# Routed-expert tiles one attention step later, and the combining of their rows re-ordered at the end of a fused layer

## The chip, the cores and the metric

The kernel runs on one core of a Trainium2 chip, in one launch. The metric is the device time of that launch in microseconds. The traces name the engines PE (TensorE), DVE (VectorE), ACT (ScalarE), POOL (GpSimd) and SP (SyncE, which only issues DMAs here).

## The reference, cut to what matters

```python
xn  = layernorm(x)                                   # x: 2 x 512 x 256
out = x + attention(xn) + moe(xn)
# attention: 16 heads of 128, causal, biases on q, k, v and output
q = (xn @ w_q + b_q); k = (xn @ w_k + b_k); v = (xn @ w_v + b_v)
attn = softmax(mask(q @ k.T / sqrt(128))) @ v
attention = attn @ w_o + b_o
# moe: one shared expert (704 wide) times a sigmoid gate, and 60 experts
# (176 wide), of which each of the 1024 tokens goes to its best 4
shared = (silu(g) * u) @ se_down * sigmoid(xn @ shared_gate)
weights, sel = top_k(softmax(xn @ gate_w.T), 4)
sparse = sum over the 4 of weights * ((silu(x @ w1_e) * (x @ w3_e)) @ w2_e)
```

## The kernel before, in words

Every product that needs float32 accuracy is done in three passes (`three`, L534): each operand is split into a high part (rounded to the fast format, a copy) and a low part (the rest, a subtraction). The copies out of PSUM are ScalarE's, the subtractions VectorE's; weights are split by ScalarE and POOL.

A **prologue** does the layer norm, the shared expert and the routing. Routing gives each token four places in a list of 91 tiles of 128 rows, each tile of one expert. POOL then writes the normalized tokens to `x_slots` in HBM with 32 indirect DMAs (`scatter`, L471 to L476), which can start only when `x_slots` has been zeroed (L324).

Then come **33 steps**, u = 0 to 32 (`step` of each engine; `run_steps`, L1407). Step u holds work of three attention units (a unit is one head of one batch; there are 32): it projects queries and keys of unit u+1 and scores them, transposes and applies the weights of unit u, projects a quarter of the values for unit u+2, and multiplies unit u-1 by `w_o`. The attention part of a step on PE is, in order: `project` of the queries, `project` of the keys, `transposes`, `output` in two halves, `scores`, `project_values`, `weigh`. Between these parts the step carries four expert tiles (`PER_STEP`): tile i = 16 n + s, with s = 4 j - 4 for step u = 4 n + j, so tiles 0 to 90 lie in steps 1 to 23 (`in_mixed(u)`: u < `MIXED_END` = 24); steps 0 and 24 to 32 have none. The transposes of the tokens of the first tiles (`turn_tokens`, L748) belong to the step ahead of the first tile step: there they wait for `ld_xt`, the load of `x_t` from `x_slots`, which waits for the whole scatter (L344). ScalarE waits for the scatter in the same step, in `up_high` of tile 0 (L963).

Each engine works through its own instruction stream in order. A step's parts meet over semaphores; those that matter here are:

- `project` of the keys writes the PSUM bank that `weigh` has filled, so it waits for `a_ot`: `attended` (L1251) has split the weighted values into a high part (L1256, VectorE) and a low part (L1258, VectorE).
- `project` of the queries waits for `a_vs`, the low part of the values (`values_low`, L1234), which waits for ScalarE's copy of them (`values_high`, L915). In ScalarE's stream that copy stands behind the first two exponentials (`exps`, L902), and these wait for VectorE's maxima.
- The first half of `output` waits for `a_qs`, its second half and the `scores` for `a_ks`: the low parts of queries and keys of unit u+1 (`low_with_bias`, L1216, VectorE).

A tile's result goes to `y_slots` in HBM. Once all tiles are stored, the rows are **combined**: for each group t of 128 tokens (eight of them) POOL fetches four blocks of rows with indirect DMAs (`fetch`, L496; one buffer `got[:, j]` for each of the four) and VectorE adds them, weighted, to `acc` (`combine`, L1278). `fetch(t, j)` waits until `combine` of t-1 has used buffer j. In the kernel before, group t is combined in step 24 + t, behind `values_low` and ahead of `attended`.

PE and the others run steps 0 to 3 as straight code, steps 4 to 19 as a loop of four passes, and steps 20 to 32 as straight code; POOL has all its steps as straight code.

Of the kernel before, what the change touches and what calls it, by code (L numbers as in the profile page):

```python
# [19 lines left out]
ACT = mybir.ActivationFunctionType  # L20
# [18 lines left out]
RING = 8  # L39
SPLITS = 4  # L40
PER_STEP = 4
MIXED_END = 24
ZERO_PARTS = 16
WARM_UP = 12
ROUND = 1.5 * 2 ** 23
# [37 lines left out]
def exists(index, count):  # L83
    return not isinstance(index, int) or 0 <= index < count
# [12 lines left out]
def round_of(n, s):  # L97

    return 2 * n + s // RING


def in_mixed(u):
    return not isinstance(u, int) or u < MIXED_END


def layer_kernel(nc, x, w_qk, w_v, w_o, b_v, b_o, gates, se_up, se_down, w_up, w_down, out):
    with ExitStack() as ctx:
# [168 lines left out]
            sem("a_" + n) for n in ("s", "mx", "max", "exp", "tp", "pth", "pt", "pv", "oth", "ot"))  # L276
        a_rs, a_out, a_acc, pad_rdy = sem("a_rs"), sem("a_out"), sem("a_acc"), sem("pad_rdy")

        block = ctx.enter_context(nc.Block())

        @block.sync
        def _(sp):
# [79 lines left out]

            def step(u, j, n):
                for m in range(PER_STEP):
                    cycle(n, 4 * j - 4 + m)
                if j == 3 and exists(n + 2, NH // 2):
                    load_qk(0, n + 2)
                    load_v(n + 2)
                if j == 0 and exists(n + 1, NH // 2):
                    load_qk(1, n + 1)  # L370
                if j == 1 and exists(n + 1, NH // 2):
                    load_o(0, n + 1)
                if j == 2 and exists(n + 1, NH // 2):
                    load_o(1, n + 1)
# [13 lines left out]
        def _(pool):  # L388
# [113 lines left out]
                    in_offset=bass.IndirectOffsetOnAxis(ap=slot[:, j, t:t + 1], axis=0)).then_inc(fetched[j], 16)  # L502

            def step(u, j, n):
                s = 4 * j - 4
                if j == 2 and exists(n + 1, NH // 2):
                    split_values(n + 1)
                    split_query_key(n + 1, 0)
                if j == 3 and exists(n + 1, NH // 2):
                    split_query_key(n + 1, 1)  # L510
                if j == 0 and 0 < n < NH // 2:
                    split_output(n, 0)
                if j == 1 and n > 0:
                    split_output(n, 1)
                for m in range(PER_STEP):
                    up_low(n, s + m + 3)
                    down_low(n, s + m + 2)
                if isinstance(u, int) and u == MIXED_END:

                    pool.wait_ge(e_up, TILES)  # L520
                    for k in range(RING // 2):
                        pool.wait_ge(y_st[k], 16 * ((TILES - 1 - 2 * k) // RING + 1))
                    for j_ in range(TOPK):
                        fetch(0, j_)
                if isinstance(u, int) and MIXED_END <= u < MIXED_END + TT - 1:
                    for j_ in range(TOPK):
                        fetch(u - MIXED_END + 1, j_)

            for u in range(UNITS + 1):
                step(u, u % 4, u // 4)  # L530
# [2 lines left out]
        def _(pe):  # L533
# [227 lines left out]
                turn_tokens(n, s + 2)  # L761

            def step(u, j, n):
                s = 4 * j - 4
                following, before, now = exists(u + 1, UNITS), exists(u - 1, UNITS), exists(u, UNITS)
                j1, n1 = (j + 1) % 4, n + (j == 3)
                j0, n0 = (j - 1) % 4, n - (j == 0)
                if following:
                    project(u + 1, j1, n1, 0)
                tile_up(n, s)  # L770
                if following:
                    project(u + 1, j1, n1, 1)
                tile_down(n, s - 1)
                if now:
                    transposes(u, 0)
                turns(n, s)
                if now:
                    transposes(u, 1)
                    transposes(u, 2)
                tile_up(n, s + 1)  # L780
                if before:
                    output(u - 1, j0, n0, 0)
                tile_down(n, s)
                if before:
                    output(u - 1, j0, n0, 1)
                turns(n, s + 1)
                if following:
                    scores(u + 1, (0, 1))
                tile_up(n, s + 2)
                if following:  # L790
                    scores(u + 1, (2,))
                tile_down(n, s + 1)
                if following:
                    scores(u + 1, (3,))
                turns(n, s + 2)
                if exists(u + 2, UNITS):
                    if due(u):
                        pe.wait_ge(a_acc, 2 * u - 1)
                    else:
                        pe.wait_ge(a_qs, 2)  # L800
                    project_values(1 - j // 2, j % 2, n + j // 2, G0)
                tile_up(n, s + 3)
                if now:
                    weigh(u, j, (0, 1))
                tile_down(n, s + 2)
                if now:
                    weigh(u, j, (2, 3))
                turns(n, s + 3)
# [34 lines left out]
        def _(act):  # L843
# [79 lines left out]
            def weights_high(u, m):  # L923
# [4 lines left out]
                act.wait_ge(a_tp, 3 * u + 1 + m)  # L928
                act.activation(probT_r[:, HI, to:to + cols], banks[bank][:, 0:cols], ACT.Copy).then_inc(a_pth, 1)  # L929

            def tanh(n, s):
                i = tile_of(n, s)
                if exists(i, TILES):
                    act.wait_ge(e_h, i + 1)
                    if due(i - 1):
                        act.wait_ge(e_hid, i - 1)
                    act.activation(sil[:, s % 2, :], banks[H_BANK][:, 0:I], ACT.Tanh, scale=0.5).then_inc(e_th, 1)
# [46 lines left out]
                    act.activation(y_sb[:, k, :], banks[Y_BANK][:, (s % 2) * D:(s % 2 + 1) * D], ACT.Copy).then_inc(e_yc, 1)  # L984

            def step(u, j, n):
                s = 4 * j - 4
                following, now = exists(u + 1, UNITS), exists(u, UNITS)
                j1 = (j + 1) % 4
                if following:  # L990
# [23 lines left out]
                down_high(n, s + 4)  # L1014
                hidden_high(n, s + 2)
                tokens_high(n, s + 4)
                if following:
                    exps(u + 1, (j + 1) % 2, (0, 1))
                if exists(u + 2, UNITS):
                    values_high(u + 2, 1 - j // 2, j % 2, G0)  # L1020
                tanh(n, s + 3)
                if following:
                    exps(u + 1, (j + 1) % 2, (2,))
                up_high(n, s + 6)
                result(n, s + 2)
                if following:
# [42 lines left out]
        def _(dve):  # L1069
# [181 lines left out]
            def attended(u):  # L1251

                dve.wait_ge(a_pv, u + 1)
                if due(u):
                    dve.wait_ge(a_out, 2 * u)
                dve.tensor_copy(oT_r[:, HI, :], banks[G1][:, :]).then_inc(a_oth, 1)  # L1256
                dve.wait_ge(a_oth, u + 1)
                dve.tensor_tensor(oT_r[:, LO, :], banks[G1][:, :], value(oT_r[:, HI, :]), ALU.subtract).then_inc(a_ot, 1)  # L1258

            def add_output(u, j, g):  # L1260
                if g == 0:
                    dve.wait_ge(a_rs, u + 1)
                    if due(u):
                        dve.wait_ge(a_acc, 2 * u)
                    else:
                        dve.wait_ge(bias_add, TT)
                    if isinstance(u, int) and u >= MIXED_END:
                        dve.wait_ge(combined, TOPK * (u - MIXED_END + 1))
                dve.wait_ge(a_out, 2 * u + 1 + g)
                for m in range(2):  # L1270
                    q = 2 * g + m
                    to = acc[:, (j // 2) * QT + q, :]
                    ins = dve.scalar_tensor_tensor(out=to, in0=banks[(G0, G1)[g]][:, m * D:(m + 1) * D],  # L1273
                                                   scalar=rsum[:, j % 2, q:q + 1], in1=to,
                                                   op0=ALU.mult, op1=ALU.add)
                ins.then_inc(a_acc, 1)

            def combine(u, t):  # L1278

                dve.wait_ge(a_acc, 2 * u)  # L1280
                for j in range(TOPK):
                    if j:
                        dve.wait_ge(combined, TOPK * t + j)
# [31 lines left out]
                                      ALU.subtract).then_inc(e_xT, 1)  # L1315

            def step(u, j, n):
                s = 4 * j - 4
                following, before, now = exists(u + 1, UNITS), exists(u - 1, UNITS), exists(u, UNITS)
                j1, j0 = (j + 1) % 4, (j - 1) % 4  # L1320
                if following:
                    low_with_bias(u + 1, j1, 0)
                hidden(n, s)
                if following:
                    low_with_bias(u + 1, j1, 1)
# [21 lines left out]
                tokens_low(n, s + 4)  # L1347
                if exists(u + 2, UNITS):
                    values_low(u + 2, 1 - j // 2, j % 2, G0)
                if isinstance(u, int) and MIXED_END <= u < MIXED_END + TT:  # L1350
                    combine(u, u - MIXED_END)
                hidden(n, s + 3)
                if now:
                    attended(u)
                hidden_low(n, s + 3)
                tokens_low(n, s + 5)

            shared_hidden(0)
            softmax()
# [46 lines left out]

def run_steps(eng, step):  # L1407

    for u in range(4):
        step(u, u % 4, u // 4)  # L1410
    with eng.Fori(1, 5) as n:
        for j in range(4):
            step(n * 4 + j, j, n)
    for u in range(20, UNITS + 1):
        step(u, u % 4, u // 4)
# [40 lines left out]
```

## Time and profile before

| what | us |
|---|---|
| median of 3 runs | 683.47 (682.04 to 687.16) |
| the profiled execution: its own time | 683.72 |
| its span in the profile | 682.0 |
| PE busy in the span | 623.2 (91%) |
| DVE busy | 479.4 (70%) |
| ACT busy | 416.7 (61%) |
| POOL busy | 415.1 (61%) |

The span is what the trace covers; the execution's own time is 1.72 us longer. PE's busy time is that of pipelined matmuls whose ends are modelled, so a busy PE can still be slower than its best. A line such as L536 is the helper `three`, from which most matmuls are issued, so matmuls are told apart by their operands. In a timeline, the bracket at the end of a row is the idle time of that engine just before the row, and what ended it.

### The profile page before, as it was taken

What the parts mean: (1) busy time and instruction counts of PE and PEld (TensorE: products, weight loads), DVE (VectorE), ACT (ScalarE), POOL (GpSimd) and SP (SyncE); (2) the same over time, 40 slices, a digit from 0 to 9 for tenths busy, and PEclk for the clock granted to TensorE, in tenths of its full rate; (3) what the DMA queues carried; (4) which work ended last, traced back from release to release, by engine and by line L of the source; (5) the groups of instructions that cost most, each with busy time, mean ns of one, the idle gap of its engine ahead of it and who ended that gap; (6) DMA issues with size and microseconds to landing.
All of it is one profiled execution on the core that took longest, in us unless ns stands there. A gap on an engine that the chain in (4) does not pass through costs nothing.

```text
span 682.0 us, 14265 instructions
## 1 busy us (share of the span) xinstructions
PE 623.2 (91%) x4189; PEld 561.1 (82%) x4189; DVE 479.4 (70%) x1121; ACT 416.7 (61%) x1046; POOL 415.1 (61%) x372
## 2 busy tenths in 40 slices
PE   7789872999999999999999999999999999887884
PEld 4578762999999998999989998999999998776774
DVE  6369660777777776767777776777777776767777
ACT  4533322778777776877677777777778774343432
POOL 3660776687666766677656875667776762344422
PEclk9889995999999999999999999999999999999999
DMA  4999935555655565555655556556655113111112
GB/s 170 269 357 326 298 110 172 179 159 169 198 179 173 175 191 165 167 178 171 193 179 166 168 160 185 186 165 180 188 178 162 40 39 94 55 31 48 47 37 87
DMA packets 73538, 109.00 MB, mean 160 GB/s; under 512 B 6401, under 2 KB 48321, under 8 KB 73481
## 3 DMA queue, kind: packets, MB, share of 16 engines
q1 hardware_dynamic: 70409, 99.97, 48.0%
q0 software_dynamic: 3072, 8.39, 3.9%
q8 instruction: 21, 0.34, 0.2%
q14 instruction: 36, 0.29, 0.1%
HBM read 79.24 MB, written 29.10 MB: 159 GB/s over the span
## 4 chain that ended last, share of the span: by engine, by line
PE 65%; DVE 10%; SPq 8%; issue 5%; POOL 5%; ACT 3%; DMA 2%; ACTq 0%; DVEq 0%
PE bank L536 55%; POOL x_slots L474 5%; SPq L324 4%; PE bank L669 3%; PE bank L744 3%; PE bank L755 3%; DVE acc L1273 2%; SPq L292 2%; DVE probT_r L1244 2%; DVE nmax L1227 2%; DMA x_slots<-zeros 2%; DVE acc L1285 1%; ACT prob L910 1%; PE bank L653 1%; DVE oT_r L1258 1%
## 5 line engine op out<-in xcount | busy, mean ns | idle before, releaser
L486 POOL TENSOR_TENSOR wup_r<-wup,wup_r 128x704 fp32r<-128x704 f32 x91 | 154.7, 1701 | 102.0 <-ACT wup_r L965 102.0
L493 POOL TENSOR_TENSOR wdn_r<-wdn,wdn_r 88x512 fp32r<-88x512 f32 x91 | 117.6, 1292 | 33.4 <-ACT wdn_r L973 33.3
L536 PE MATMUL bank<-xnT_r,wqk_r 128*128 128x512 f32 x384 | 103.1, 404 | 16.1 <-DVE oT_r L1258 10.1
L536 PE MATMUL bank<-wup_r,xT_r 128*128 128x352 f32 x546 | 106.0, 329 | 0.0
L910 ACT ACTIVATE prob<-bank,nmaxs 128x128 f32<-128x128 f32 (+3 forms) x128 | 67.1, 529 | 49.5 <-DVE nmaxs L1232 49.5
L536 PEld LDWEIGHTS bank<-xnT_r,wqk_r 128*128 128x128 f32 x384 | 68.5, 188 | 32.2 <-issue 19.4
L536 PEld LDWEIGHTS bank<-wup_r,xT_r 128*128 128x128 f32 x546 | 88.1, 189 | 2.2
L536 PE MATMUL bank<-wdn_r,hT_r 88*128 88x256 f32 x546 | 81.9, 286 | 0.0
L965 ACT ACTIVATE wup_r<-wup 128x704 fp32r<-128x704 f32 x91 | 72.5, 798 | 15.1 <-issue 15.1
L536 PE MATMUL bank<-kT_r,qT_r 128*128 128x256 f32 (+2 forms) x384 | 78.8, 333 | 1.2 <-DVE probT_r L1244 1.2
L536 PEld LDWEIGHTS bank<-wdn_r,hT_r 88*128 88x128 f32 x546 | 74.6, 190 | 2.1
L536 PE MATMUL bank<-probT_r,v_r 128*128 128x256 f32 (+2 forms) x384 | 71.5, 325 | 2.0 <-DVE acc L1273 2.0
L500 POOL DMA_INDIRECT got<-y_slots,slot x32 | 31.4, 980 | 63.9 <-DVE acc L1285 49.1
L1227 DVE TENSOR_REDUCE nmax<-bank 128x1 f32<-128x128 f32 (+3 forms) x128 | 58.0, 482 | 13.2 <-PE bank L653 13.1
L536 PEld LDWEIGHTS bank<-probT_r,v_r 128*128 128x128 f32 x384 | 60.1, 190 | 6.5 <-issue 2.2
L1244 DVE TENSOR_TENSOR probT_r<-bank,probT_r 128x512 fp32r<-128x512 f32 (+1 forms) x96 | 53.6, 593 | 14.5 <-ACT probT_r L929 14.5
L984 ACT ACTIVATE y_sb<-bank 128x256 f32<-128x256 f32 x91 | 35.0, 384 | 41.6 <-PE bank L536 40.9
L536 PEld LDWEIGHTS bank<-kT_r,qT_r 128*128 128x128 f32 x384 | 57.3, 190 | 2.7 <-issue 1.4
L536 PE MATMUL bank<-wo_r,oT_r 128*128 128x256 f32 x384 | 55.7, 285 | 1.5 <-DVE oT_r L1258 1.5
L973 ACT ACTIVATE wdn_r<-wdn 88x512 fp32r<-88x512 f32 x91 | 56.5, 621 | 0.0
L536 PE MATMUL bank<-wv_r,xnT_r 128*128 128x256 f32 x384 | 54.5, 292 | 0.0
L1273 DVE SCALAR_TENSOR_TENSOR acc<-bank,rsum,acc 128x256 f32<-128x256 f32 x128 | 52.7, 474 | 1.2 <-PE bank L536 1.2
(146 smaller groups left out, 1183.4 us busy)
## 6 DMA issues: line engine op xcount, KB each, us to landing
wup<-w_up SPq DMA_DIRECT2D x91, 352.0 KB, 3.5
wdn<-w_down SPq DMA_DIRECT2D x91, 176.0 KB
x_t<-x_slots SPq DMA_DIRECT2D x45, 256.0 KB, 2.7
y_slots<-y_sb SPq DMA_DIRECT2D x45, 256.0 KB, 2.4
x_slots<-zeros SPq DMA_DIRECT2D x11, 768.0 KB, 8.0
wqk_in<-w_qk SPq DMA_DIRECT2D x16, 257.0 KB, 2.9
x_slots<-zeros SPq DMA_DIRECT2D x5, 640.0 KB, 8.1
wv_in<-w_v SPq DMA_DIRECT2D x8, 256.0 KB, 3.2
```

The costliest lines, as they stand in the source:

```text
L474: pool.indirect_dma_start(out=x_slots[:, :], out_offset=bass.IndirectOffsetOnAxis(ap=slot[:, j, t:t + 1], axis=0), in_=xn[:, t, :], in_off ...
L486: pool.tensor_tensor(wup_r[:, LO, s % SPLITS, :], wup[:, s % RING, :], value(wup_r[:, HI, s % SPLITS, :]), ALU.subtract).then_inc(e_up, 1)
L493: pool.tensor_tensor(wdn_r[:, LO, s % SPLITS, :], wdn[:, s % RING, :], value(wdn_r[:, HI, s % SPLITS, :]), ALU.subtract).then_inc(e_dn, 1)
L500: pool.indirect_dma_start(out=got[:, j, :], out_offset=None, in_=y_slots[:, :], in_offset=bass.IndirectOffsetOnAxis(ap=slot[:, j, t:t + 1] ...
L536: ins = pe.matmul(out_, stationary(a), moving(b), start=first and m == 0, stop=last and m == 2)
L910: ins = act.activation(prob[:, P_AT[q]:P_AT[q] + keys], banks[S_BANKS[bank]][:, at:at + keys], ACT.Exp, bias=nmaxs[:, b, q:q + 1], scale=S ...
L965: act.activation(wup_r[:, HI, s % SPLITS, :], wup[:, s % RING, :], ACT.Copy).then_inc(e_uph, 1)
L973: act.activation(wdn_r[:, HI, s % SPLITS, :], wdn[:, s % RING, :], ACT.Copy).then_inc(e_dnh, 1)
L984: act.activation(y_sb[:, k, :], banks[Y_BANK][:, (s % 2) * D:(s % 2 + 1) * D], ACT.Copy).then_inc(e_yc, 1)
L1227: ins = dve.tensor_reduce(nmax[:, b, q:q + 1], banks[S_BANKS[bank]][:, at:at + (q + 1) * P], AX.X, ALU.max, negate=True)
L1244: dve.tensor_tensor(probT_r[:, LO, to:to + cols], banks[bank][:, 0:cols], value(probT_r[:, HI, to:to + cols]), ALU.subtract).then_inc(a_pt, 1)
L1273: ins = dve.scalar_tensor_tensor(out=to, in0=banks[(G0, G1)[g]][:, m * D:(m + 1) * D], scalar=rsum[:, j % 2, q:q + 1], in1=to, op0=ALU.mul ...
```

## The change

Five things:

- Tiles start in step 2 (`FIRST_STEP`) instead of 1, and end in step 24 (`MIXED_END` = 25) instead of 23. All engines take their tile numbers from the new offset.
- Combining is done as `COMBINED_AT` says: groups 0 and 1 in step 26, 2 and 3 in step 27, and 4, 5, 6, 7 in steps 28, 29, 30, 31. The first group of a step stands at the head of VectorE's step, between the low parts of the queries and of the keys; the second group stands at the step's end. POOL's first fetch is issued in step 25, and each combined group is followed by the fetch of the next.
- In steps from 25 on, ScalarE copies the values ahead of the first exponentials instead of behind them.
- In these steps ScalarE makes the weighted values' high part (`attended_high`, between the third and the last exponential); VectorE makes only the low part.
- Steps 0 to 7 are straight code, and the loop has three passes (steps 8 to 19).

```diff
+FIRST_STEP = 2
+MIXED_END = 25
+COMBINED_AT = {26: (0, 1), 27: (2, 3), 28: (4,), 29: (5,), 30: (6,), 31: (7,)}
...
-                s = 4 * j - 4
+                s = 4 * (j - FIRST_STEP)
...
         @block.gpsimd  (step)
-                if isinstance(u, int) and MIXED_END <= u < MIXED_END + TT - 1:
-                    for j_ in range(TOPK):
-                        fetch(u - MIXED_END + 1, j_)
+                for t in COMBINED_AT.get(u, ()):
+                    if t + 1 < TT:
+                        for j_ in range(TOPK):
+                            fetch(t + 1, j_)
...
         @block.scalar
+            def attended_high(u):
+                act.wait_ge(a_pv, u + 1)
+                act.wait_ge(a_out, 2 * u)
+                act.activation(oT_r[:, HI, :], banks[G1][:, :], ACT.Copy).then_inc(a_oth_act, 1)
...
+                if not in_mixed(u) and exists(u + 2, UNITS):
+                    values_high(u + 2, 1 - j // 2, j % 2, G0)
                 if following:
                     exps(u + 1, (j + 1) % 2, (0, 1))
-                if exists(u + 2, UNITS):
+                if in_mixed(u) and exists(u + 2, UNITS):
                     values_high(u + 2, 1 - j // 2, j % 2, G0)
                 tanh(n, s + 3)
                 if following:
                     exps(u + 1, (j + 1) % 2, (2,))
+                if now and not in_mixed(u):
+                    attended_high(u)
...
         @block.vector
-                dve.tensor_copy(oT_r[:, HI, :], banks[G1][:, :]).then_inc(a_oth, 1)
-                dve.wait_ge(a_oth, u + 1)
+                if in_mixed(u):
+                    dve.tensor_copy(oT_r[:, HI, :], banks[G1][:, :]).then_inc(a_oth, 1)
+                    dve.wait_ge(a_oth, u + 1)
+                else:
+                    dve.wait_ge(a_oth_act, u - MIXED_END + 1)
...
                 if following:
                     low_with_bias(u + 1, j1, 0)
+                if isinstance(u, int) and u in COMBINED_AT:
+                    combine(COMBINED_AT[u][0], u - 1)
                 hidden(n, s)
                 if following:
                     low_with_bias(u + 1, j1, 1)
...
-                if isinstance(u, int) and MIXED_END <= u < MIXED_END + TT:
-                    combine(u, u - MIXED_END)
                 hidden(n, s + 3)
                 if now:
                     attended(u)
                 hidden_low(n, s + 3)
                 tokens_low(n, s + 5)
+                if isinstance(u, int):
+                    for t in COMBINED_AT.get(u, ())[1:]:
+                        combine(t, u)
...
 def run_steps(eng, step):
-    for u in range(4):
+    for u in range(8):
         step(u, u % 4, u // 4)
-    with eng.Fori(1, 5) as n:
+    with eng.Fori(2, 5) as n:
```

## Rows read from the trace of the kernel before

**Rows 1.** The page: PE's busy time, and the costliest group of POOL.

```profile
PE 623.2 (91%) x4189; PEld 561.1 (82%) x4189; DVE 479.4 (70%) x1121; ACT 416.7 (61%) x1046; POOL 415.1 (61%) x372
...
L486 POOL TENSOR_TENSOR wup_r<-wup,wup_r 128x704 fp32r<-128x704 f32 x91 | 154.7, 1701 | 102.0 <-ACT wup_r L965 102.0
```

**Rows 2.** Timeline of step 0: start us, us, engine, line, operation, [idle before].

```profile
92.11 3.03 PE L536 MATMUL bank<-xnT_r,wqk_r 128*128 128x512 f32 x12 [1.50 <-DVE v_r L1237]
...
99.66 0.23 PE L653 MATMUL bank<-maskb,identb 128*128 128x128 bf16 x1
...
109.70 0.97 POOL L474 DMA_INDIRECT x_slots<-xn,slot  x1 [0.30 <-issue]
...
115.11 0.69 PE L755 MATMUL bank<-ident,x_t 128*128 128x128 f32 x2 [15.22 <-DMA x_t<-x_slots]
```

**Rows 3.** Chain that ended last, tile steps: the same piece of successive steps (start, us).

```profile
153.71 5.05 PE bank L536 x36
...
173.25 5.05 PE bank L536 x36
...
232.39 5.05 PE bank L536 x36
...
252.07 4.34 PE bank L536 x30
...
272.93 5.05 PE bank L536 x36
```

**Rows 4.** Timeline of PE: the queries' projection, first of steps 24, 26, 27.

```profile
573.15 1.55 PE L536 MATMUL bank<-xnT_r,wqk_r 128*128 128x512 f32 x6
...
599.13 1.63 PE L536 MATMUL bank<-xnT_r,wqk_r 128*128 128x512 f32 x6 [0.61 <-DVE v_r L1237]
...
612.89 1.64 PE L536 MATMUL bank<-xnT_r,wqk_r 128*128 128x512 f32 x6 [0.61 <-DVE v_r L1237]
```

**Rows 5.** Timeline of steps 26 and 27, around the boundary at 612.89.

```profile
605.21 1.30 POOL L435 TENSOR_TENSOR wv_r<-wv_in,wv_r 128x512 fp32r<-128x512 f32 x1
...
610.19 2.09 PE L536 MATMUL bank<-probT_r,v_r 128*128 128x512 f32 x12
...
611.42 0.60 ACT L920 ACTIVATE v_r<-bank 128x512 fp32r<-128x512 f32 x1
...
612.66 2.04 DVE L1285 SCALAR_TENSOR_TENSOR acc<-got,top,acc 128x256 f32<-128x256 f32 x4
...
613.41 1.11 POOL L500 DMA_INDIRECT got<-y_slots,slot  x1 [4.86 <-DVE acc L1285]
...
614.62 0.68 DVE L1256 CAST oT_r<-bank 128x512 fp32r<-128x512 f32 x1
614.63 0.69 ACT L896 ACTIVATE qT_r<-bank,bias_qk 128x512 fp32r<-128x512 f32 x1 [1.38 <-PE bank L536]
...
616.18 1.65 PE L536 MATMUL bank<-xnT_r,wqk_r 128*128 128x512 f32 x6 [1.64 <-DVE oT_r L1258]
...
618.58 0.75 DVE L1219 SCALAR_TENSOR_TENSOR kT_r<-bank,bias_qk,kT_r 128x512 fp32r<-128x512 f32 x1 [1.89 <-ACT kT_r L900]
618.67 1.70 PE L536 MATMUL bank<-wo_r,oT_r 128*128 128x256 f32 x12
```

**Rows 6.** The fetches of `got` (L500): from issue to landing.

```profile
DMA to landing us min/median/max: 2.7/2.8/3.8
```

**Rows 7.** Timeline of PE, prologue: a pause and the work behind it.

```profile
29.64 10.11 PE L536 MATMUL bank<-xnT_r,seup_r 128*118 128x512 f32 x36 [4.10 <-DVE s_hid_sb L1201]
```

**Rows 8.** Stretches of 2 us there: PE, PEld, DVE, ACT, POOL busy; granted clock; DMA.

```profile
28.00:30.00 2.00, 0.36 (x1) 0.40 (x2) 1.20 (x6) 1.49 (x4) 2.00 (x3) 0.92 0.85 268
30.00:32.00 2.00, 2.00 (x6) 1.44 (x6) 0.47 (x4) 0.94 (x3) 1.92 (x3) 0.50 1.09 371
32.00:34.00 2.00, 2.00 (x8) 1.52 (x7) 1.37 (x9) 0.65 (x2) 1.75 (x2) 0.73 1.09 381
```

**Rows 9.** Timeline of step 31: the weights' low part, the last of its kind.

```profile
669.20 1.62 DVE L1244 TENSOR_TENSOR probT_r<-bank,probT_r 128x512 fp32r<-128x512 f32 x3 [0.39 <-ACT probT_r L929]
```

More of the change, by code:

```diff
@@ L41 @@
 PER_STEP = 4
-MIXED_END = 24
+FIRST_STEP = 2
+MIXED_END = 25
+COMBINED_AT = {26: (0, 1), 27: (2, 3), 28: (4,), 29: (5,), 30: (6,), 31: (7,)}
 ZERO_PARTS = 16
@@ L99, in round_of, with combined_before @@
     return 2 * n + s // RING
+def combined_before(u):
+    if not isinstance(u, int):
+        return 0
+    return sum(len(ts) for step, ts in COMBINED_AT.items() if step < u) + (1 if u in COMBINED_AT else 0)
 def in_mixed(u):
@@ L277, in layer_kernel @@
         a_rs, a_out, a_acc, pad_rdy = sem("a_rs"), sem("a_out"), sem("a_acc"), sem("pad_rdy")
+        a_oth_act = sem("a_oth_act")
         block = ctx.enter_context(nc.Block())
@@ L364, in step @@
                 for m in range(PER_STEP):
-                    cycle(n, 4 * j - 4 + m)
+                    cycle(n, 4 * (j - FIRST_STEP) + m)
                 if j == 3 and exists(n + 2, NH // 2):
@@ L763, in step @@
             def step(u, j, n):
-                s = 4 * j - 4
+                s = 4 * (j - FIRST_STEP)
                 following, before, now = exists(u + 1, UNITS), exists(u - 1, UNITS), exists(u, UNITS)
@@ L986, in step @@
             def step(u, j, n):
-                s = 4 * j - 4
+                s = 4 * (j - FIRST_STEP)
                 following, now = exists(u + 1, UNITS), exists(u, UNITS)
@@ L1266, in add_output @@
                         dve.wait_ge(bias_add, TT)
-                    if isinstance(u, int) and u >= MIXED_END:
-                        dve.wait_ge(combined, TOPK * (u - MIXED_END + 1))
+                    if combined_before(u + 1):
+                        dve.wait_ge(combined, TOPK * combined_before(u + 1))
                 dve.wait_ge(a_out, 2 * u + 1 + g)
@@ L1276, in add_output, with combine @@
                 ins.then_inc(a_acc, 1)
-            def combine(u, t):
-                dve.wait_ge(a_acc, 2 * u)
+            def combine(t, units):
+                dve.wait_ge(a_acc, 2 * units)
                 for j in range(TOPK):
@@ L1317, in step @@
             def step(u, j, n):
-                s = 4 * j - 4
+                s = 4 * (j - FIRST_STEP)
                 following, before, now = exists(u + 1, UNITS), exists(u - 1, UNITS), exists(u, UNITS)
```

## The prediction

> **What bounds the kernel now.** I read the page first: TensorE is busy 91% of the span and no other engine is above 70% [rows 1], so time is to be won only where TensorE stands, or where another engine makes its step longer. The timeline shows two such places. The first is the head. Step 0 begins on TensorE at 92.11 and its last score is done at 99.66 + 0.23 = 99.89; then TensorE stands 15.22 us, until the first tokens' tile has come back from `x_slots` [rows 2]. The last of the 32 scatters is issued by POOL at 109.70, and each takes 0.97 + 0.30 = 1.27 us; what TensorE does has no part in that chain. The second place is the tail without tiles. There the queries' projections of two successive steps start 13.76 us apart (599.13, 612.89) [rows 4], and in each of these steps TensorE stands twice: 0.61 us before the queries (it waits for the values' low part) and 1.64 us before the keys (it waits for the weighted values' low part, which stands behind the combining on VectorE) [rows 4, 5]. Without these waits a step would take 13.76 - 0.61 - 1.64 = 11.5 us. The first step of the tail, 24, took (612.89 - 573.15) - 2 x 13.76 = 12.2 us: combining came behind its queries, so its next step bore the long wait.
>
> The chain of waits through the tile steps shows the third thing: the same piece returns after 19.54 us in straight code (153.71, 173.25), after 19.68 us inside the loop (232.39, 252.07), and after 20.86 us across a jump back (252.07, 272.93) [rows 3].
>
> **Head.** Tiles one step later means that step 0 and the attention part of step 1 need nothing from the scatter; the first instruction that does is the turning of tile 0's tokens, now at the end of step 1's scores. From 99.89 to that point lies one step without tiles: 99.89 + 13.76 = 113.65 at the old pace, 111.5 at TensorE's own. Both are before 115.11, so the first tile step starts when it did and one attention step is done by then. The number of steps stays 33, so the tail has one step less: **-13.76 us**. If TensorE's clock holds over the remaining pause of 1.5 to 3.6 us, up to 1.7 more is won at the head; I take nothing (below).
>
> What else moves there: POOL now meets a values' and a query-key split in the first tile step, ahead of the low parts of tile 3. These are two subtractions (the longest 1.30 us [rows 5]) and three copies that I bound by the same row: 6.5 us at most. POOL stands 102 us in all ahead of such low parts, waiting for ScalarE, that is 4.4 us in each of 23 tile steps [rows 1], and the ring holds tiles in advance; so I take zero, at worst 2 us once. SP issues one `w_o` load earlier, ahead of tile 8's weights: no wait on it is open. ScalarE and POOL still wait for the scatter in the step ahead of the tiles, and behind that wait stand the same instructions as before. Zero.
>
> **Loop.** One jump back less saves 20.86 - 19.68 = 1.18 us, and four steps leave the loop for straight code, 4 x 0.14 = 0.56: **-1.7 us** (bounds: 0, since longer straight code could cost fetches that no row shows, and 1.7).
>
> **Tail, steps without combining or with one group.** With the values copied ahead of the exponentials the low part is ready about 1 us earlier than at present: the copy began at 611.42, though TensorE had been past the values since the weighing's start at 610.19 and needed some 0.2 us for their last matmul to end [rows 5]. That is more than the 0.61 TensorE waited. The high part of the weighted values, 0.68 on VectorE, becomes one copy of 0.60 on ScalarE, and the combining of 2.04 us no longer stands ahead of it: the low part is ready 0.1 + 0.60 + 0.69, about 1.5 us, behind the weighing's end, and the keys' turn comes only 1.5 us after the queries' start. Both waits go. Step 25 then takes 11.5 instead of 12.2: **-0.7 us**.
>
> The combining, however, now stands between the low parts of queries and keys. Count from the start of the queries: their last matmul ends at 1.64, ScalarE copies until 2.4 (0.69), VectorE subtracts until 3.2 (0.75), combines until 5.2 (2.04) and makes the keys' low part until 5.95 (0.75) [rows 4, 5]. The second half of the output product and the scores wait for that; without it they would go at about 4.9 (before, 619.47 - 616.18 = 3.3 us behind the keys' start, worked out below), so a new wait of about 1.1 us replaces the two old ones. Before, that second half began at 618.67 + 0.80 = 619.47, and the next queries could have begun at 612.89 + 13.76 - 0.61 = 626.04, so 6.5 us follow. A step with one group at its head takes 6.0 + 6.5 = 12.5 us. Steps 26 and 29: 2 x (12.5 - 13.76) = **-2.6 us**.
>
> **Tail, the pairs.** Group 1 stands at the end of step 26, group 2 at the head of step 27, with only the queries' low part between them; likewise 3 and 4. Group 2's rows can be fetched only as group 1's buffers come free. Group 1 starts about 1.5 us into step 27 (behind the low part above). POOL's first fetch starts 613.41 - 612.66 = 0.75 us behind the start of combining [rows 5], at 2.25, and the others follow about every 1.3 us (0.97 + 0.30; the first is 1.11), at 3.6, 4.9 and 6.2. A landing takes 2.8 us from its issue [rows 6], so the fourth block is there at 9.0, the combining ends at 9.5, the keys' low part at 10.3. The step takes 10.3 + 6.5 = 16.8 us, and so does step 28: 2 x (16.8 - 13.76) = **+6.0 us**. With every fourth landing at the slowest of 3.8 it is 8.0.
>
> In each of these two steps TensorE stands from 4.9 to 10.3, 5.4 us. The trace has a pause of 4.10 us, in the prologue [rows 7]: the granted clock fell to half with it, and over the 6 us around its end it was 0.92, 0.50 and 0.73 [rows 8], which is 2 x (0.08 + 0.50 + 0.27) = 1.7 us of full clock lost. The pauses of 1.64 show no such loss. 5.4 lies beyond the 4.10, so I take 1.7 for each: **+3.4 us** (bounds 0 and 5). For the head's pause, up to 3.6, the nearest row is also the 4.10, and before the change the clock had fallen there too: no difference.
>
> The Trainium skill ("TensorE: Matmul & The Clock Gate", section "Why this matters for your kernels") asks that TensorE have no gaps beyond about 3 us between bursts of matmuls, since the clock drops to half behind them. That rule speaks against the pairs, and for a head pause of 3.6 us it leaves the sum as it stands; if the pause were nearer to 1.5 us, the sum by the rule would be 1.7 us lower.
>
> **Tail, the end.** In steps 30 and 31 the copy on ScalarE stands ahead of the last exponentials (+0.6), and group 7 (2.04) now stands ahead of the weights' low part, where VectorE had only 0.39 us idle [rows 9]; the quicker start of step 30 (the wait of 1.64 is gone) gives part back. My working by the same counting gives **+0.9 us** (bounds -0.5 and 2).
>
> **Sum.** -13.8 - 1.7 - 0.7 - 2.6 + 6.0 + 3.4 + 0.9 = -8.5 us on the span of 682.0, so 673.5; with the 1.72 us that lie around the span, 675.3. The profiled execution took 683.72, 0.25 above the median of 683.47, so no further correction; the ratio is 0.988.
>
> **The rivals.**
> 1. The clock holds over the 5.4 us pauses: +3.4 falls away, 671.9; with the clock also held at the head, 670.2. For it: two pauses in a dense tail. Against it: the 4.10 us pause.
> 2. The fetches land late in the pairs (3.8 us, and POOL's issue is slower next to four at once): +2 to +4, 677 to 679. For it: the longest landing is 3.8; against it: the median is 2.8.
> 3. The head wait isn't filled, because something in step 0 or 1 still needs the scatter: the 13.76 is lost, 689.1, inside 1% of before. I find no such wait in the streams; the one hidden risk is that the scatter slows under the new work beside it.
> 4. Slower: the fetch chain stays late. Group 5 is fetched in step 28 behind group 4 and POOL's `w_o` split, the last landing about 15 us into a step of 16.8 (18.5 at half clock), and needed 3.2 us into step 29: 5 to 6.7 us of slack. If POOL comes later than that, steps 29, 30 and 31 too have the long wait: 3 x (4.3 + 1.7) = +18, 693.3. Nothing in the profile says that POOL would be so late; beyond 6.7 us it decides.
>
> **How the numbers follow.** My forecast (both pauses at half clock) has 0.50, rival 1 has 0.24, rival 2 has 0.13, rival 3 has 0.07, rival 4 has 0.06. A measurement of this kernel can tell about 1% from no change, so "faster" means below 676.6, and "slower" above 690.3. Of the forecast about 0.42 lies below 676.6, all of rival 1, little of rival 2: 0.66 faster. Rivals 2 and 3 and the rest of the forecast: 0.27 the same. Slower 0.07. The range leaves out rivals 3 and 4 and the far end of the bounds: 669 to 680.
>
> **What would show it.** Head: the pause in front of the first token turning shrinks from 15.22 us to under 4, still at about 115, with the first tile step where it was. Loop: two jumps back, not three. Tail: the queries' starts 12.5 apart in step 26 and 29, 16.8 to 18.5 in 27 and 28; in these two TensorE waits about 5 us for the keys' low part, VectorE stands inside the combining waiting for `got`, and the granted clock dips to half behind it. The prediction is wrong if the first tile step starts later than 115, if the steps 27 and 28 are as short as 26, or if other steps have the long wait too.

## The result and the profile after

The changed kernel takes 672.91 us (median, 672.29 to 674.29) against 683.97 for the kernel before on the same chip: a ratio of 0.984, 95% interval 0.9805 to 0.9873. That is faster by more than 1%, and 2.4 us below the forecast of 675.3. The profiled execution took 673.29; its span is 671.5, against 682.0.

The page of the changed kernel, to be read against [rows 1]: busy time, and TensorE's granted clock in 40 slices.

```profile
PE 630.9 (94%) x4189; PEld 568.9 (85%) x4189; DVE 478.1 (71%) x1114; ACT 421.3 (63%) x1053; POOL 414.3 (62%) x372
...
PEclk8799999999999999999999999999999999999898
```

TensorE issues the same 4189 matmuls, in a span 10.5 us shorter, and is still busy 7.7 us longer than before, because matmuls at half clock take longer. Of these, 2.5 us lie in the prologue (80.1 busy up to step 0 against 77.6, at a mean granted clock of 0.93 against 0.96); most of the rest lies in steps 27 and 28 and at the end, where the last digits of the clock row dip.

The head, against [rows 2] (PE's timeline; the bracket is the idle time before a row):

```profile
91.10 3.05 PE L549 MATMUL bank<-xnT_r,wqk_r 128*128 128x512 f32 x12 [1.50 <-DVE v_r L1259]
...
102.20 3.35 PE L549 MATMUL bank<-xnT_r,wqk_r 128*128 128x512 f32 x12
...
113.86 0.44 PE L768 MATMUL bank<-ident,x_t 128*128 128x128 f32 x2 [3.49 <-DMA x_t<-x_slots]
```

The step that begins at 102.20 now lies in the old pause, which has shrunk from 15.22 us to 3.49; the first tokens still arrive when the scatter lets them, at 113.86.

The chain through the tile steps, against [rows 3] (start, us; the jump back lies between the first two rows):

```profile
309.42 5.05 PE bank L549 x36
...
329.20 5.05 PE bank L549 x36
...
348.88 5.05 PE bank L549 x36
```

A step in the loop takes 19.68 as before, but a jump back now takes 329.20 - 309.42 = 19.78, where it took 20.62 to 20.86.

The tail, against [rows 4]: the first matmuls of steps 26 to 30, the second half of the output product in steps 26 to 28, the last transposes and the last weighing.

```profile
580.02 1.56 PE L549 MATMUL bank<-xnT_r,wqk_r 128*128 128x512 f32 x6
...
585.83 0.98 PE L549 MATMUL bank<-wo_r,oT_r 128*128 128x256 f32 x6 [0.60 <-DVE kT_r L1241]
...
592.33 1.56 PE L549 MATMUL bank<-xnT_r,wqk_r 128*128 128x512 f32 x6
...
602.57 1.65 PE L549 MATMUL bank<-wo_r,oT_r 128*128 128x256 f32 x6 [4.92 <-DVE kT_r L1241]
...
610.49 1.56 PE L549 MATMUL bank<-xnT_r,wqk_r 128*128 128x512 f32 x6
...
620.71 1.65 PE L549 MATMUL bank<-wo_r,oT_r 128*128 128x256 f32 x6 [4.90 <-DVE kT_r L1241]
...
629.69 1.56 PE L549 MATMUL bank<-xnT_r,wqk_r 128*128 128x512 f32 x6
...
642.00 1.56 PE L549 MATMUL bank<-xnT_r,wqk_r 128*128 128x512 f32 x6
...
655.48 1.31 PE L682 MATMUL bank<-ident,prob 128*128 128x128 f32 x10 [2.26 <-ACT prob L923]
...
660.84 3.52 PE L549 MATMUL bank<-probT_r,v_r 128*128 128x512 f32 x12 [2.62 <-DVE acc L1298]
```

A step with one group takes 12.31 us (580.02 to 592.33, and 629.69 to 642.00); the steps with a second group before them take 18.16 and 19.20, and in both TensorE waits 4.9 us for the keys' low part. What that part waits for is seen in VectorE's and POOL's timeline of step 27, against [rows 5]:

```profile
593.86 2.04 DVE L1310 SCALAR_TENSOR_TENSOR acc<-got,top,acc 128x256 f32<-128x256 f32 x4
594.60 1.07 POOL L512 DMA_INDIRECT got<-y_slots,slot  x1 [5.92 <-DVE acc L1310]
...
598.48 0.94 POOL L512 DMA_INDIRECT got<-y_slots,slot  x1 [0.30 <-issue]
...
601.37 0.48 DVE L1310 SCALAR_TENSOR_TENSOR acc<-got,top,acc 128x256 f32<-128x256 f32 x1 [0.82 <-DMA got<-y_slots,slot]
601.77 0.75 DVE L1241 SCALAR_TENSOR_TENSOR kT_r<-bank,bias_qk,kT_r 128x512 fp32r<-128x512 f32 x1
```

Group 1 stands at the end of VectorE's step 26, which falls into TensorE's step 27. It is combined at 593.86, and only then can POOL refill its buffers: four fetches from 594.60 to 598.48, a landing 2.9 us behind the last, and the keys' low part behind that. The clock in stretches of 2 us (the columns are those of [rows 8]):

```profile
602.00:604.00 2.00, 1.43 (x6) 1.43 (x7) 2.00 (x5) 0.00 (x0) 1.66 (x2) 0.59 0.23 61
604.00:606.00 2.00, 2.00 (x11) 1.91 (x10) 1.90 (x8) 0.00 (x0) 1.43 (x2) 0.56 0.35 82
...
622.00:624.00 2.00, 2.00 (x10) 1.91 (x10) 1.89 (x7) 0.00 (x0) 1.69 (x3) 0.50 0.42 117
624.00:626.00 2.00, 2.00 (x7) 1.24 (x6) 1.10 (x3) 0.00 (x0) 0.82 (x2) 0.50 0.23 66
...
662.00:664.00 2.00, 2.00 (x10) 1.90 (x9) 0.00 (x0) 0.00 (x0) 0.00 (x0) 0.55 0.03 8
```

Behind both 4.9 us pauses the mean granted clock is 0.50 to 0.59, so for most of these stretches it is at the lower of its two levels (1.2 of 2.4 GHz), and so it is in the last weighing (0.55).

Where the 10.5 us came from, between the same marks of the two traces: up to the first tokens' arrival 1.25 (115.11 to 113.86); the 21 tile steps between the marks of the chain 3.35 (415.95 to 412.60); from the first queries behind the last tile to the end 5.92 (108.85 to 102.93). Nothing makes the 1.25 the change's: that moment lies at 114.29 to 115.11 in the three kernels without the shift and at 113.86 to 116.69 in the seven with it, and step 0 itself begins anywhere between 90.2 and 93.6.

### The profile page after: what moved, and what is told of

Read it like the earlier page. It is cut to its first block, busy times and chain, and to the rows that moved or that the text cites. A ratio compares the mean times of both kernels' runs of the same rounds, so it can differ in the third digit from the quotient of the medians.

```text
span 671.5 us, 14095 instructions
## 1 busy us (share of the span) xinstructions
PE 630.9 (94%) x4189; PEld 568.9 (85%) x4189; DVE 478.1 (71%) x1114; ACT 421.3 (63%) x1053; POOL 414.3 (62%) x372
## 4 chain that ended last, share of the span: by engine, by line
PE 73%; SPq 8%; POOL 5%; DVE 4%; issue 3%; DMA 3%; ACT 2%; DVEq 0%; ACTq 0%; POOLq 0%
PE bank L549 62%; SPq L336 5%; POOL x_slots L486 5%; PE bank L682 4%; PE bank L757 3%; PE bank L768 3%; SPq L304 2%; DMA x_slots<-zeros 2%; DVE acc L1310 1%; PE bank L666 1%; DVE probT_r L1266 1%; DMA got<-y_slots,slot 1%; SPq L330 1%; POOL got L512 1%; DVE acc L1298 1%
## 5 line engine op out<-in xcount | busy, mean ns | idle before, releaser
L549 PE MATMUL bank<-kT_r,qT_r 128*128 128x256 f32 (+2 forms) x384 | 81.4, 341 | 1.2 <-DVE probT_r L1266 1.2
L549 PE MATMUL bank<-probT_r,v_r 128*128 128x256 f32 (+2 forms) x384 | 73.2, 331 | 2.6 <-DVE acc L1298 2.6
L549 PE MATMUL bank<-wo_r,oT_r 128*128 128x256 f32 x384 | 58.2, 290 | 13.1 <-DVE kT_r L1241 11.6
L549 PEld LDWEIGHTS bank<-probT_r,v_r 128*128 128x128 f32 x384 | 61.5, 194 | 7.3 <-issue 2.8
L549 PEld LDWEIGHTS bank<-wo_r,oT_r 128*128 128x128 f32 x384 | 52.1, 195 | 14.5 <-DVE kT_r L1241 12.6
L549 PEld LDWEIGHTS bank<-kT_r,qT_r 128*128 128x128 f32 x384 | 59.6, 197 | 2.8 <-issue 1.4
```

Of the source, the lines that this page charges most:

```text
L549: ins = pe.matmul(out_, stationary(a), moving(b), start=first and m == 0, stop=last and m == 2)
```

## The experiments

The theory was that of the prediction: the shift fills the head and saves one step; the new order of the tail's copies and combining shortens each of its steps; and most of the step is paid back in the two steps where a second group is combined behind buffers that are only just free, with the clock on top. Its rivals: that the loop's new form does most of it; that ScalarE's copies do; that in the pairs the clock costs nothing; and that it is VectorE's load, not the fetches, that makes the pairs long.

**The loop alone.** The kernel before, with only the steps 4 to 7 taken out of the loop.

```diff
-    for u in range(4):
+    for u in range(8):
-    with eng.Fori(1, 5) as n:
+    with eng.Fori(2, 5) as n:
```

> The kernel before with eight straight steps and three passes of the loop; nothing else changed. Theory A (a jump back costs 1.18 us and each step in the loop 0.14, as forecast): 1.7 us less, about 682. Theory B (the loop's cost as a whole goes, as the changed kernel's tile steps show, 21 of them in 412.6 instead of 416.0 us): 3.4 us less, about 680.5, and no step boundary of more than 19.9 us.

Ratio 0.9987 (0.9973 to 1.0002): no difference that can be told from none, at most 1.8 us of 684. That excludes the 3.4 us of theory B and leaves the 1.7 us of theory A possible. Of the loop, the chain of waits (a jump back between the first two rows) and ScalarE's copy of the queries show:

```profile
330.13 4.34 PE bank L536 x30
...
350.31 5.05 PE bank L536 x36
...
369.99 5.05 PE bank L536 x36
```

```profile
its engine sat idle before it (us, times) until:
  PE bank L536: 24.3, 30
  issue: 3.8, 2
```

A jump back costs 20.18 - 19.68 = 0.5 here (0.6 at the other one), and ScalarE stands 1.9 us at each with nothing to wait for. In the changed kernel this idle time does not occur at all, and the jump costs 0.1. The 21 tile steps take 413.28 us in this trace, 2.7 less than before, so most of the changed kernel's 3.35 comes with the loop's new form; of the change's 10.5 us it is the smaller part. The profiled execution was the quickest of this kernel's twelve (680.76; median 683.11), so its rows are on the low side.

**The tail's new order without the shift.** The changed kernel with tiles from step 1 again, one group in each of the steps 25 to 30 and the last two in step 31, so that no pair stands in front of the keys.

```diff
-FIRST_STEP = 2
-MIXED_END = 25
-COMBINED_AT = {26: (0, 1), 27: (2, 3), 28: (4,), 29: (5,), 30: (6,), 31: (7,)}
+FIRST_STEP = 1
+MIXED_END = 24
+COMBINED_AT = {25: (0,), 26: (1,), 27: (2,), 28: (3,), 29: (4,), 30: (5,), 31: (6, 7)}
```

> The changed kernel with its tiles back in steps 1 to 23, and one group combined at the head of each of the steps 25 to 30, the last two in step 31. Theory A (the shift buys one step at the head, and the pairs that it forces cost nearly as much in the tail): the pause at the head is 15 us again, no step of the tail is longer than 12.5 us, and the time is about that of the changed kernel, 673 to 675. Theory B (the shift brings all of the gain, and the new order of the tail nothing): 684 to 686.

675.08 us, ratio 0.9886 (0.9855 to 0.9917). PE's timeline: the first tokens, and the keys' low part in one of the five equal steps.

```profile
115.08 0.69 PE L768 MATMUL bank<-ident,x_t 128*128 128x128 f32 x2 [13.71 <-DMA x_t<-x_slots]
...
606.72 1.56 PE L549 MATMUL bank<-xnT_r,wqk_r 128*128 128x512 f32 x6
...
612.53 0.98 PE L549 MATMUL bank<-wo_r,oT_r 128*128 128x256 f32 x6 [0.59 <-DVE kT_r L1241]
...
619.03 1.56 PE L549 MATMUL bank<-xnT_r,wqk_r 128*128 128x512 f32 x6
```

The head's pause is back at 13.71 us, and every step of the tail but the first takes 12.30. The new order alone is worth 1.1%, and the change as a whole only 2 to 3 us more, which the two intervals hardly tell apart, though it has a step less.

**The shift without the new order.** The kernel before with tiles in steps 2 to 24 and the same loop as the changed kernel; group t is combined in step 25 + t as before, and the last two both in step 31.

```diff
-MIXED_END = 24
+MIXED_END = 25
-                s = 4 * j - 4
+                s = 4 * (j - 2)
...
+                if isinstance(u, int) and u == UNITS - 1:
+                    combine(u - 1, TT - 2)
```

> The kernel before with its tiles in steps 2 to 24 and the shorter loop, everything else in the old order: one group behind the values' low part in steps 25 to 30, the sixth at the head of step 31 and the seventh where it was. Theory A (the head's pause is filled and no pair makes a pause): steps of 13.76 us in the tail, one fewer; 13.8 and 3.4 us less than before and 1 to 3 more at the end, 668 to 670, faster than the changed kernel. Theory B (the gain comes from the new order of the tail): 680 or more.

671.87 us, ratio 0.9822 (0.9792 to 0.9852). PE's timeline: the first tokens, two steps of the tail, the last weighing.

```profile
115.12 0.69 PE L755 MATMUL bank<-ident,x_t 128*128 128x128 f32 x2 [2.26 <-DMA x_t<-x_slots]
...
595.88 1.64 PE L536 MATMUL bank<-xnT_r,wqk_r 128*128 128x512 f32 x6 [0.61 <-DVE v_r L1237]
...
609.63 1.64 PE L536 MATMUL bank<-xnT_r,wqk_r 128*128 128x512 f32 x6 [0.61 <-DVE v_r L1237]
...
660.05 3.86 PE L536 MATMUL bank<-probT_r,v_r 128*128 128x512 f32 x12 [6.51 <-DVE acc L1273]
```

The shift works by itself: the pause is 2.26 us, the tail's steps keep their 13.75 with both old waits, and the jumps back cost 0.1 here too. It loses some 6 us at the end (from step 30's queries on 34.0 us, before 27.9), where 1 to 3 were expected: VectorE combines two groups ahead of the last weighing, which waits 6.51 us for them and then takes 3.86 instead of 2.18, at a granted clock of 0.50. So each half of the change brings 8 to 13 us alone, and both together no more than the shift alone: the pairs use up the rest.

**Two sets of fetch buffers.** The changed kernel, with `got` twice as large and groups fetched two ahead.

```diff
-        got = sb1("got", [P, TOPK, D])
+        got = sb1("got", [P, 2 * TOPK, D])
...
-                    if t + 1 < TT:
+                    if t + 2 < TT:
                         for j_ in range(TOPK):
-                            fetch(t + 1, j_)
+                            fetch(t + 2, j_)
```

> The changed kernel with two sets of the four buffers that the fetches fill, so that a group's fetch waits for the group before the last. Theory A (steps 27 and 28 wait for rows that can't be fetched before the buffers come free): these steps fall from 18.2 and 19.2 us to about 13.2 (two groups of 2.04 on VectorE ahead of the keys' low part), TensorE's pause there from 4.9 to about 1.7, the granted clock stays at 1.00, and the time is about 662. Theory B (VectorE's own work or POOL sets these steps): 669 or more, with pauses of 3 us or more left.

666.91 us, ratio 0.9739 (0.9711 to 0.9766), some 6 us below the changed kernel, though not the 662 of theory A. PE, VectorE and POOL in the timeline:

```profile
585.83 3.21 DVE L1312 SCALAR_TENSOR_TENSOR acc<-got,top,acc 128x256 f32<-128x256 f32 x4
...
586.38 1.35 POOL L447 TENSOR_TENSOR wqk_r<-wqk_in,wqk_r 128x512 fp32r<-128x512 f32 x1
...
601.95 2.04 DVE L1312 SCALAR_TENSOR_TENSOR acc<-got,top,acc 128x256 f32<-128x256 f32 x4
...
604.71 0.98 PE L550 MATMUL bank<-wo_r,oT_r 128*128 128x256 f32 x6 [1.58 <-DVE kT_r L1242]
```

The combining in the pairs is 2.04 without a gap, TensorE's wait falls from 4.9 to 1.58, and steps 27 and 28 take 13.4 each. So it was the one set of buffers, and the fetches behind it, that made the pairs long; VectorE's own load of two groups costs the 1.1 us above 12.3. Step 26 became longer (15.02), which is part of what theory A missed: its combining took 3.21 with POOL's split of weights running beside it, and the clock fell behind TensorE's wait of 1.78.

**The pause filled.** The changed kernel, with 38 matmuls whose result nothing reads between the halves of the output product in steps 27 and 28: the waits stay, and TensorE does not stand.

```diff
                 tile_down(n, s)
+                if isinstance(u, int) and u in FILLED:
+                    for _ in range(FILL):
+                        pe.matmul(banks[S_BANKS[2]][:, 0:2 * P], identb[:, :], ...)
```

> The changed kernel with 38 matmuls of 128x256 more between the two halves of the output product in steps 27 and 28, about 4.8 us of work on TensorE whose result nothing reads. Theory A (the clock, which falls to half behind the pauses of 4.9 us, makes these steps 1.7 and 2.7 us longer): the granted clock stays at 1.00 there, the steps take 16.5 us each instead of 18.2 and 19.2, and the time is about 4 us less than the changed kernel's, 668 to 669. Theory B (the fetches and VectorE set these steps, the clock costs nothing on the path): both steps as before, 673.

671.29 us, ratio 0.9811 (0.9784 to 0.9837). The timeline of steps 27 and 28, PE and the last fetch of step 27:

```profile
594.01 1.56 PE L550 MATMUL bank<-xnT_r,wqk_r 128*128 128x512 f32 x6
...
600.18 0.94 POOL L513 DMA_INDIRECT got<-y_slots,slot  x1 [0.30 <-issue]
...
604.05 0.48 DVE L1315 SCALAR_TENSOR_TENSOR acc<-got,top,acc 128x256 f32<-128x256 f32 x1 [1.83 <-DMA got<-y_slots,slot]
...
605.25 0.98 PE L550 MATMUL bank<-wo_r,oT_r 128*128 128x256 f32 x6 [1.74 <-DVE kT_r L1246]
...
611.75 1.56 PE L550 MATMUL bank<-xnT_r,wqk_r 128*128 128x512 f32 x6
...
622.02 0.98 PE L550 MATMUL bank<-wo_r,oT_r 128*128 128x256 f32 x6 [0.78 <-DVE kT_r L1246]
...
628.51 1.56 PE L550 MATMUL bank<-xnT_r,wqk_r 128*128 128x512 f32 x6
```

The clock stays full, and from the second half of the output to the next queries both steps take 6.50 (605.25 to 611.75, 622.02 to 628.51). In the changed kernel these stretches take 7.92 and 8.98. So the clock costs 1.4 and 2.5 us there, 3.9 together. Step 28 is now 16.76. Step 27 gains only 0.4 of its 1.4, because the low part came 1.0 later: the last block was added 3.9 us behind its issue (600.18 to 604.05), a landing as slow as the slowest of [rows 6]. From step 25's queries to the end this trace is 2.8 us shorter (100.2 against 102.9), but its first tokens arrived 1.5 later. The time, 671.29 where theory A had 668 to 669, has the right sign and is too near to the scatter of the runs to tell more; that the clock is the price is shown by the two stretches.

**The weighted values' high part back on VectorE.** The changed kernel without `attended_high`.

```diff
-                if now and not in_mixed(u):
-                    attended_high(u)
```

> The changed kernel with the weighted values' high part back on VectorE in all steps. Theory A (once combining is gone from ahead of it, the copy costs the same on either engine, 0.68 or 0.60, and on ScalarE it holds up the last exponentials): every step of the tail within 0.2 us of the changed kernel's, the end 0.5 to 2 us shorter, 671 to 673. Theory B (ScalarE's copy is what lets the keys go early): TensorE waits 0.6 us or more ahead of the keys in every step from 26 on, 675 or more.

673.56 us, ratio 0.984 (0.9817 to 0.9862): the same as the changed kernel. The keys' wait is 0.20 in all steps in both. That wait went because the combining moved, and ScalarE's copy has no part in it; the first step of the old tail, with no combining ahead of its keys, waited 0.21 too. The end is 28.6 instead of 29.5 us, as theory A had it, which the time is too coarse to show. One row tells something else: the last weighing is slow here too, behind a shorter pause.

```profile
661.12 3.51 PE L549 MATMUL bank<-probT_r,v_r 128*128 128x512 f32 x12 [2.21 <-DVE acc L1293]
```

**The values copied late again.** The changed kernel, with `values_high` behind the first two exponentials in every step.

```diff
-                if not in_mixed(u) and exists(u + 2, UNITS):
-                    values_high(u + 2, 1 - j // 2, j % 2, G0)
                 if following:
                     exps(u + 1, (j + 1) % 2, (0, 1))
-                if in_mixed(u) and exists(u + 2, UNITS):
+                if exists(u + 2, UNITS):
```

> The changed kernel with the values copied behind the first two exponentials again. Theory A (the copy is late by these exponentials, and the next queries wait for it): 0.6 us of waiting ahead of the queries in each of five steps, 3 us more, 675 to 677. Theory B (the combining at the head of the step hides it): the same steps, 673.

676.45 us, ratio 0.9882 (0.9856 to 0.9908), some 3 us above the changed kernel. The wait ahead of the queries is back in steps 26, 27 and 30, though not in 28 and 29, the two behind the long pauses:

```profile
595.05 3.04 PE L549 MATMUL bank<-xnT_r,wqk_r 128*128 128x512 f32 x12 [0.61 <-DVE v_r L1257]
```

Steps with one group take 13.14 instead of 12.31. Of ScalarE's two new copies this one counts, at 0.8 us a step.

**Combining in small pieces.** The kernel with two sets of buffers, where the 32 weighted additions are no longer done four at a time but one or two at a time in VectorE's gaps, from step 25 on (up to three and four at a time in steps 30 and 31); and in step 30 ScalarE's last exponential goes ahead of its copy. The four numbers of a step in `COMBINED_AT` are now the additions done at each of four places in it.

```diff
-COMBINED_AT = {26: (0, 1), 27: (2, 3), 28: (4,), 29: (5,), 30: (6,), 31: (7,)}
+COMBINED_AT = {25: (0, 0, 2, 1), 26: (1, 1, 2, 1), 27: (1, 1, 2, 1), 28: (1, 1, 2, 1),
+               29: (1, 1, 2, 1), 30: (1, 0, 3, 1), 31: (0, 0, 4, 0)}
...
                 tokens_low(n, s + 4)
+                combine(u, 1)
                 if exists(u + 2, UNITS):
                     values_low(u + 2, 1 - j // 2, j % 2, G0)
+                combine(u, 2)
```

> The changed kernel with two sets of fetch buffers, and the 32 additions of the combining spread one or two at a time over VectorE's idle stretches (one between the low parts of queries and keys, one ahead of the values' low part, two behind it, one at the step's end) from step 25 on; in step 30 the last exponential goes ahead of ScalarE's copy. Theory A (pauses in the tail come from whole groups of 2.04 us in front of the keys, and from the fetches): steps 25 to 29 at 11.4 to 11.8 us, no pause above 0.5, the clock at 1.00, the end 1 to 2 us shorter than the changed kernel's; about 655 to 657. Theory B (VectorE has no room, each addition delays the step by its 0.5 us): steps of 13 us and more, 663 or more.

657.81 us, ratio 0.9621 (0.9599 to 0.9643): better than both kernels, 15 us below the changed one. PE's timeline:

```profile
603.43 1.56 PE L549 MATMUL bank<-xnT_r,wqk_r 128*128 128x512 f32 x6
...
614.90 1.56 PE L549 MATMUL bank<-xnT_r,wqk_r 128*128 128x512 f32 x6
...
643.47 2.18 PE L549 MATMUL bank<-probT_r,v_r 128*128 128x512 f32 x12 [1.94 <-DVE acc L1300]
```

Steps 27 to 29 take 11.47 (step 26 takes 11.96), the second half of the output waits for nothing, the end takes 26.4 instead of 29.5, and the clock holds through the tail. The profiled execution was the quickest of five (654.56), so its rows are on the low side. A step at TensorE's own pace was worked out ahead as 11.5.

## Why the prediction was right, and where it was not

| term | forecast | measured |
|---|---|---|
| head, one step less | -13.76 | -13.76 |
| loop | -1.7 | -3.35 |
| step 25 | -0.7 | -0.78 |
| steps 26 and 29 | -2.6 | -2.90 |
| pairs, waits alone | +6.0 | +5.94 |
| pairs, clock | +3.4 | +3.9 |
| end | +0.9 | +1.64 |
| prologue, not shown to be the change's | 0 | -1.25 |

The measured terms add up to -10.56 us, and the spans differ by 10.5. The head's term is the price of one step of the old tail, in both columns. The time alone would not have told the forecast from rival 1: 672.91 lies nearer to 671.9 than to 675.3, because the loop and the prologue gave more than was forecast. The trace decides between them.

**Head.** As forecast, and rival 3 fell with it: 3.49 us of pause against "under 4", and the first tile step stands as far behind the tokens' arrival as before. The kernel without the shift has the long pause, and the one with the shift alone has 2.26. That the clock at the head makes no difference held too: from 114 to 118 it is 0.56 and 0.58, and behind the long pause it was 0.50 and 0.64 in the 4 us from 115.

**Steps with one group.** The wait ahead of the queries is gone, the one ahead of the keys is 0.20 where I had none, and the new one is 0.60 where I had about 1.1, so a step takes 12.31 and not 12.5. The step of the working that failed is the cause of the keys' wait: I put the credit on two things, ScalarE's copy and the combining's new place. With the copy taken back the wait stays away and the time is the same, so the place alone does it.

**Pairs.** The mechanism and its times were right: the fourth block was to be combined at 9.0 us into the step, and it was at 601.37 - 592.33 = 9.04; the second half of the output was to start at 10.3, and it did at 10.24 and 10.22. With the 6.50 behind it a pair step is 16.73, and the filled kernel shows 16.76. TensorE stood 4.9 us and not 5.4, as its work ahead of the pause ended that much later than I had it. The two sets of buffers show the cause. Rival 2, late landings, did not occur in the changed kernel's pairs; in the filled one a late landing cost 1.0. Rival 4 did not occur: step 29 is 12.31.

**Clock.** Rival 1 fell: the clock did not hold. The price of 1.7 a pause, taken from the one in the prologue, was of the right size: 1.4 was lost in step 27 and 2.5 in step 28, where half clock lasted longer. The Trainium skill ("TensorE: Matmul & The Clock Gate", section "Why this matters for your kernels") warns of gaps above about 3 us. In the pairs the trace agrees. It does not at the end of the kernel: there TensorE stood 2.26 and then, 2.7 us of work later, 2.62 us, and the clock fell behind the second; it fell behind 2.21 with the copy back on VectorE, and held behind 2.03 before the change and 1.94 in the best version. With the new order but no shift it fell behind the pause of 2.25 already (0.86 and then 0.50 in the 4 us from 656).

**End.** This term was mis-sized, +1.64 for +0.9. I let the clock hold there. In the kernel before, step 30 and the last weighing were (PE's timeline):

```profile
654.14 1.64 PE L536 MATMUL bank<-xnT_r,wqk_r 128*128 128x512 f32 x6 [0.61 <-DVE v_r L1237]
...
672.59 2.18 PE L536 MATMUL bank<-probT_r,v_r 128*128 128x512 f32 x12 [2.03 <-DVE acc L1273]
```

The last weighing now takes 3.52 instead of 2.18, 1.34 us more, so without the clock the end would have cost 0.3: the waits ahead of the last transposes and the last weighing grew by 0.5 and 0.6, and the quicker run of step 30 up to its weighing gave 0.7 back. What the longer waits did to the clock I had not seen.

**Loop.** Mis-sized as well. I took one jump back off at 1.18 and left the other two at their price. They fell to 0.1 each. Straight code alone brings them to 0.5 and 0.6, and with the new tail to 0.7: the 21 tile steps take 413.28 and 413.62 us there, 2.7 and 2.3 less than before. The seven shifted kernels have 412.6 to 412.8, with the old tail and with the new, so the shift brings the last 0.5 to 1.0 us. What in the shift does it is open. Without the 1.65 won here beyond the forecast and the prologue's 1.25, the span would be 674.4, where 673.5 was forecast.

**What the change leaves.** The step won at the head was worth 13.76, and 9.84 of it went into steps 27 and 28, because eight groups have to be combined in six steps with one set of buffers.

## What to carry to other kernels

When work is packed into fewer steps, look at the buffer between them: two groups in a row through one set cost the whole round of free, fetch and land, whatever the engine that uses them has to spare. Long optional work on an engine that also feeds the bottleneck is best cut into its single instructions and put in that engine's gaps: four additions in a step cost nothing in pieces of 0.5 us here (11.47 in steps 27 to 29, the pace without them), and 0.8 us as a block of 2.04. And price a pause twice, once for the wait and once for the clock behind it.

## What the runs showed of the hardware

- A jump back of the loop cost 0.9 to 1.2 us before, 0.5 to 0.7 in the two kernels with the same tile numbers and one pass less, and 0.1 in all kernels with the shifted tiles. Where it is dear, ScalarE stands 1.9 to 2.5 us at it with nothing to wait for that the trace shows. The cause is open.
- Four weighted additions on VectorE took 3.21 us instead of 2.04 while POOL split weights beside them. The Trainium skill ("GPSIMD Engine Reference", section "1. Specifications") says that GpSimd's interfaces to SBUF are shared with VectorE, and that they contend when VectorE's instruction has two inputs there; the traces agree. Nine single additions, in six of the kernels, began beside a split of POOL and took 0.74 to 1.39 us instead of 0.48, and each of them ended 0.28 to 0.29 us behind that split, whatever its length. Ten that began in the last 0.2 us of a split took no longer than usual, and four of 0.63 to 0.73 us began beside one of POOL's fetches. By these rows an addition waits for the split that it meets; no run took the splits away.
- The clock fell behind a pause of 1.78 us in the kernel with two sets of buffers (it was 0.67 and then 0.50 in the 4 us that followed), though pauses of 1.64 us, one in each step, had left it alone before. And behind pauses of 2.25 and 2.26 us ahead of the last transposes it held in four kernels, the changed one among them, and fell in the one with the new order but no shift. The length of a single pause does not tell alone.
